# Halving classes 2, 4 and 6 instead of 2 and 5 in a pairwise-interaction kernel

## Chip, cores and metric

The kernel runs on one core of one Trainium2 chip. The metric is device time in microseconds (us) of one execution. The engines are PE (matrix), DVE (vector, "VectorE"), ACT ("ScalarE"), POOL ("GpSimd", here only the issuer of gathers) and SP (issuer of the other transfers).

## What is computed

For each of 2048 samples, 40 embedding rows of 32 numbers are looked up. Each of the 780 pairs of fields has a 32x32 matrix, and gives one number z. A small network of three layers follows.

```python
e = jnp.stack([tbl_0[ids[:, 0]], ..., tbl_39[ids[:, 39]]], axis=1)   # 2048 x 40 x 32
vi = e[:, _I_IDX, :]                       # 780 pairs i < j
vj = e[:, _J_IDX, :]
z = jnp.einsum('bke,kef,bkf->bk', vi, W, vj)
h = jnp.concatenate([z, dense_ctx], axis=1)
h = jnp.maximum(h @ W_top1 + b_top1, 0.0)  # 512
h = jnp.maximum(h @ W_top2 + b_top2, 0.0)  # 256
y = h @ W_top3
```

## The kernel before

**Tiles, slots, classes.** The batch is cut into 16 tiles of 128 samples. A tile has 25 slots (0 to 24), and a slot two pieces (s.0 and s.1): a piece is one bank of PSUM, 512 columns. The slots form seven classes: 0 (slots 0 to 3), 1 (4 to 7), 2 (8 to 11), 3 (12 to 15), 4 (16 to 19), 5 (20 to 23) and 6 (slot 24). The "second, fourth and sixth" classes of the change are those with the numbers 1, 3 and 5; in this text "the first class" is number 0.

**A piece.** PE multiplies the transposed rows of a field (`et`, or `et_hot` for four fields with small tables) by the pair matrices `w_sb` into one of three banks `a_ps` (a_of, L460) and signals `a_ready`. DVE multiplies the bank by the rows of the fields that are met, `vt`, and writes `prod` (multiply, L722 or L734), which frees the bank (`a_free`). One sample lies in each partition, so the sum over the 32 elements is still to be made. PE makes it with transposes of `prod` slices against the identity that accumulate in `z_ps` (sums_of, L476): 32 transposes for each class of 128 sums, spread over four steps. ScalarE copies the result to `zt` (L616), and PE feeds it to the first layer (top1, L493).

**A halved class.** For a class in `HALVED` the columns of `w` are laid out so that a slot's first piece holds elements 0 to 15 of both of its fields and the second piece elements 16 to 31. DVE multiplies the first piece into `prod` (L716) and the second in place in its bank (L718). Later it adds that bank to `prod` (add_halves, L745), and this add frees the bank. Such a class needs 16 transposes, not 32, and one more DVE instruction per slot. The classes 1 and 4 are halved.

**The order.** Each engine goes through one loop over steps n, one step per slot, and each piece of work stands at a step by a table. PE's step is: a_of(s.0), sums_of, sources (transposes of new rows, L404), a_of(s.1), then hot_sources, hot_values, top1, top2, top3. The sums of a class stand two to five steps behind its last slot (`SUM_AT`), so those of class 3 at steps 17 to 20, of class 4 at 21 to 24, of class 5 at steps 0 to 3 of the next tile. DVE's step is multiply(s.0), the add of the slot before if that is halved, multiply(s.1), split_low (L684). The first product of a class waits until the sums of the class that last used its half of `prod` are made.

**Rows.** POOL gathers the rows of 36 fields, one indirect DMA for each field and tile (L387), into a ring of six `raw` buffers. A tile has five groups of fields, A1, A2, B1, B2 (8 gathers each) and S1 (4). A group waits until the one six before it in the ring has been split (L684) and copied to `vt` (met_fields, L574 to L578). The gathers of A2 of the next tile thus wait for A1's copy, B2's for B1's copy. A1 and A2 are copied to `vt` at step 20, B1 at step 24, and the copy waits until the last product of an older class has been made from `vt`: class 4 of the tile before for A1 and A2, class 5 for B1 and B2 (`V_LAST`). In a halved class the "last product" is the add of its last slot. A1 for the tile after next waits for S1's copy at step 11.

Of the kernel before, what the change touches and what calls it, by code (L numbers as in the profile page):

```python
# [52 lines left out]
OWN, CROSS = (0, 2), (1, 3, 4, 5)  # L53


HALVED = (1, 4)
HALF = EMB // 2
Z_BANKS = 2

# [20 lines left out]
def k_base(s):  # L80

    k, at = CLASS_OF[s], s % 4
    if k in OWN and at > 1:
        return 64 + 28 * (at - 2)
    return 0 if k == 6 else 32 * at
# [87 lines left out]
def sums_at(n):  # L173

    out = []
    for k in range(CLASSES):
        count = 8 if k == 6 else HALF if k in HALVED else EMB
        for i, at in enumerate(SUM_AT[k]):
# [14 lines left out]
def build(nc, ids, ids_hot, tables, w, dense, w1, b1, w2, b2, w3, ident, pick, rows, out):  # L193
    with ExitStack() as ctx:
# [199 lines left out]
        def _(pe):  # L394
# [39 lines left out]
            def a_of(x):  # L434
# [6 lines left out]
                if half == 0:  # L441
# [4 lines left out]
                    for p in range(PAIRS):  # L446
                        if HOT_FROM[p] == s and t % 2 == 0:
                            pe.wait_ge(hot_in[p], 16 * (t // 2 + 1))
                halved = CLASS_OF[s] in HALVED
                at = W_AT[s] + (512 * half if halved else 0)  # L450
# [220 lines left out]
        def _(dve):  # L671
# [21 lines left out]
            def multiply(x):  # L693
# [14 lines left out]
                a = a_ps[:, x % A_BANKS]  # L708
                if k in HALVED:
                    place, column = V_B if k == 5 else V_A, column  # L710
# [27 lines left out]
            def add_halves(n):  # L738

                t, s = divmod(n, SLOTS)  # L740
                k, column, bank = CLASS_OF[s], k_base(s), (2 * n + 1) % A_BANKS
                done = sum(CLASS_OF[r] in HALVED for r in range(s))
                dve.wait_ge(half_ready, 4 * len(HALVED) * t + done + 1)
                of = prod[:, BUF_OF[k], 0:HALF, column:column + 2 * BLOCK].rearrange("p e (j i) -> p j e i", j=2)
# [4 lines left out]
            for n in range(FIRST, LAST):  # L749
# [6 lines left out]

                late = 0 < n <= END and CLASS_OF[(n - 1) % SLOTS] in HALVED
                if 0 <= n < END:
# [72 lines left out]
```

## Time and profile before

| | |
|---|---|
| runs | 1329.70, 1333.33, 1339.41 us; median 1333.33 |
| the profiled execution | 1336.0 us, of which the span 1334.2 |
| granted PE clock, mean of the span | 0.829 |
| transposes L476 into z_ps | 2,688 in two groups (2,560 and 128), 295 ns mean for the first |
| adds L745 | 128, 680 ns |
| gathers L387 | 576, 955 ns |
| HBM read | 23.31 MB, 17 GB/s over the span |

A matmul's mean duration is longer than the distance from one to the next, since matmuls overlap in the array; the distances are read from the chain of waits. A clock of 1.0 is the full 2.4 GHz, 0.5 is 1.2 GHz. "Idle before, releaser" gives the time in which an engine stood still before an instruction, and whose signal ended it; "remote" is a signal whose sender the profile could not name.

### The profile page before, as it was taken

How to read it: one execution, taken by the hardware profiler on the slowest of the kernel's cores; microseconds unless marked ns; L12 is line 12 of the kernel's file. 1: busy time of each engine (PE TensorE's matmuls, PEld its weight loads, DVE VectorE, ACT ScalarE, POOL GpSimd, SP SyncE). 2: the span in 40 equal slices, each digit the busy share in tenths (PEclk: the TensorE clock that was granted, in tenths of full speed). 3: DMA queues.
4: the chain of work that ended last, by engine and by line, in shares of the span. 5: the costliest groups of instructions: out<-in, count | busy, mean ns of one | idle time of the engine just before them, and what ended most of it. 6: DMA issues, size and time to landing. Idle time of an engine off the chain costs nothing.

```text
span 1334.2 us, 15741 instructions
## 1 busy us (share of the span) xinstructions
PE 847.8 (64%) x5920; PEld 779.6 (58%) x5920; DVE 643.9 (48%) x1035; ACT 438.5 (33%) x907; POOL 550.4 (41%) x580
## 2 busy tenths in 40 slices
PE   0215768386673857658477583866838577483998
PEld 0215667276573746647376572766738467473997
DVE  3407546164461635535255461644616355361785
ACT  4615314133241323413234131342313333142431
POOL 7772433625336253342633326343362633426100
PEclk9999868688785988868788686886958889696999
DMA  7313101111011110201101011010110211011110
GB/s 154 107 28 99 36 14 32 25 30 33 18 30 28 28 33 19 44 17 33 23 19 42 16 39 20 19 43 16 38 19 19 45 26 36 17 25 31 27 29 1
DMA packets 68468, 45.33 MB, mean 34 GB/s; under 512 B 14022, under 2 KB 65514, under 8 KB 68266
## 3 DMA queue, kind: packets, MB, share of 16 engines
q1 hardware_dynamic: 49544, 34.78, 9.7%
q0 software_dynamic: 18432, 9.47, 5.4%
q8 instruction: 47, 0.77, 0.2%
q14 instruction: 27, 0.22, 0.1%
q10 hardware_dynamic: 418, 0.09, 0.0%
HBM read 23.31 MB, written 0.01 MB: 17 GB/s over the span
## 4 chain that ended last, share of the span: by engine, by line
PE 49%; another core or an unknown queue 28%; DVE 10%; issue 8%; ACT 2%; POOL 1%; DMA 0%; DVEq 0%; ACTq 0%
PE z_ps L476 19%; PE a_ps L460 17%; PE h_ps L493 6%; DVE prod L734 4%; DVE prod L722 3%; PE t_ps L404 3%; PE h_ps L503 2%; DVE prod L745 2%; PE o_ps L419 2%; POOL raw L387 1%; ACT w_sb L547 1%; PE h_ps L511 1%; DVE prod L716 0%; DVE w_sb L679 0%
## 5 line engine op out<-in xcount | busy, mean ns | idle before, releaser
L387 POOL DMA_INDIRECT raw<-tbl_d,ids_sb x576 | 550.2, 955 | 688.9 <-ACT vt L576 249.6
L460 PE MATMUL a_ps<-w_sb,et 128*128 128x256 f32 (+3 forms) x1152 | 338.8, 376 | 406.3 <-DVE prod L734 244.0
L460 PEld LDWEIGHTS a_ps<-w_sb,et 128*128 128x128 f32 x1152 | 204.2, 219 | 445.2 <-DVE prod L734 255.1
L476 PE MATMUL z_ps<-id_sb,prod 128*128 128x128 f32 (+1 forms) x2560 | 386.0, 295 | 3.0 <-issue 2.9
L734 DVE TENSOR_TENSOR prod<-a_ps,vt 128x512 f32<-128x512 f32 (+1 forms) x256 | 162.2, 653 | 427.3 <-remote 317.5
L476 PEld LDWEIGHTS z_ps<-id_sb,prod 128*128 128x128 f32 (+1 forms) x2560 | 328.9, 152 | 14.9 <-issue 4.2
L722 DVE TENSOR_TENSOR prod<-a_ps,vt 128x512 f32<-128x512 f32 x256 | 169.0, 688 | 115.7 <-remote 49.4
L563 ACT ACTIVATE et<-t_ps 64x512 fp32r<-64x512 f32 (+1 forms) x80 | 43.4, 543 | 417.0 <-PE t_ps L404 396.3
L493 PE MATMUL h_ps<-zt,w_sb 128*128 128x128 f32 (+1 forms) x896 | 150.2, 294 | 6.8 <-issue 6.6
L493 PEld LDWEIGHTS h_ps<-zt,w_sb 128*128 128x128 f32 (+1 forms) x896 | 135.2, 209 | 9.6 <-issue 7.6
L716 DVE TENSOR_TENSOR prod<-a_ps,vt 128x512 f32<-128x512 f32 x128 | 88.1, 688 | 42.7 <-PE z_ps L476 17.2
L589 ACT ACTIVATE hot<-hot_ids,rows_sb 125x512 fp32r<-125x512 int32 x128 | 91.8, 717 | 50.0 <-remote 23.6
L718 DVE TENSOR_TENSOR a_ps<-a_ps,vt 128x512 f32<-128x512 f32 x128 | 88.7, 693 | 29.8 <-PE a_ps L460 15.9
L404 PE MATMUL t_ps<-id_sb,hl 128*128 128x128 f32 x288 | 55.2, 319 | 66.0 <-DVE hl L684 49.3
L616 ACT ACTIVATE zt<-z_ps 128x128 f32<-128x128 f32 (+2 forms) x112 | 30.6, 275 | 173.1 <-PE z_ps L476 158.8
L745 DVE TENSOR_TENSOR prod<-a_ps,prod 128x512 f32<-128x512 f32 x128 | 87.0, 680 | 0.0
L596 ACT ACTIVATE hot<-hot 125x512 fp32r<-125x512 f32 x128 | 80.7, 631 | 3.8
L404 PEld LDWEIGHTS t_ps<-id_sb,hl 128*128 128x128 f32 x288 | 39.6, 164 | 70.8 <-issue 40.2
L460 PE MATMUL a_ps<-w_sb,et_hot 128*128 128x256 f32 (+2 forms) x256 | 71.8, 352 | 0.2 <-DVE prod L745 0.2
L574 ACT ACTIVATE vt<-raw 128x256 f32<-128x256 f32 (+1 forms) x80 | 49.0, 613 | 55.4 <-DVE prod L745 30.6
L419 PE MATMUL o_ps<-hot,table 125*64 125x256 f32 x256 | 57.4, 309 | 0.5 <-ACT et_hot L602 0.5
L555 ACT ACTIVATE hl<-raw 128x256 fp32r<-128x256 f32 (+1 forms) x80 | 30.7, 384 | 57.4 <-PE t_ps L404 43.8
(30 smaller groups left out, 446.9 us busy)
## 6 DMA issues: line engine op xcount, KB each, us to landing
et<-et SPq DMA_DIRECT2D x128, 128.0 KB
raw<-tbl_d,ids_sb POOLq DMA_INDIRECT x576
w_sb<-w_d SPq DMA_DIRECT2D x40, 128.0 KB
hot_ids<-ids_hot_d SPq DMA_DIRECT2D x16, 250.0 KB
et_hot<-et_hot SPq DMA_DIRECT2D x16, 128.0 KB, 2.2
et<-et SPq DMA_DIRECT2D x32, 64.0 KB
w_sb<-w_top_d SPq DMA_DIRECT2D x1, 1792.0 KB
w_sb<-w_d SPq DMA_DIRECT2D x10, 112.0 KB
```

The costliest lines, as they stand in the source:

```text
L387: pool.indirect_dma_start(out=raw[:, q % RAWS, i, :], out_offset=None, in_=tables[f], in_offset=bass.IndirectOffsetOnAxis(ap=ids_sb[:, t / ...
L404: last = nc.tensor.transpose(t_ps[:, u, :], pair, id_sb[:])
L419: last = mm(o_ps[0:64, i, :], of.bitcast(F32R), hot[0:PART, unit % HOT_RING, i, :].bitcast(F32R), start=k == 0 and i == 0, stop=k == PARTS ...
L460: last = mm(a_ps[:, bank, column % 512:column % 512 + width], of.bitcast(F32R), w_sb[:, at:at + width].bitcast(F32R), start=True, stop=Tru ...
L476: last = mm(z_ps[0:rows, c % Z_BANKS, 0:P], of, id_sb[:], is_transpose=True, start=e == 0, stop=e == count - 1, skip_group_check=True)
L493: last = mm(h_ps[:, o, :], w1_sb[0:rows, k, P * o:P * o + P], zt[0:rows, k, :], start=k == 0 and o == 0, stop=k == CLASSES - 1, skip_group ...
L589: copy(hot[0:PART, unit % HOT_RING].bitcast(F32R), hot_ids[0:PART], ACT.Abs, bias=rows_sb[0:PART, k:k + 1]).then_inc(hot_distance, 1)
L716: tt(to, a, of, ALU.mult).then_inc(a_free[x % A_BANKS], 1)
L718: tt(a, a, of, ALU.mult).then_inc(half_ready, 1)
L722: last = tt(prod[:, BUF_OF[k], :, column:column + BLOCK], a.rearrange("p (e i) -> p e i", e=EMB), vt[:, :, place:place + BLOCK], ALU.mult)
L734: last = tt(to.rearrange("p e (j i) -> p j e i", j=count), of.rearrange("p j (e i) -> p j e i", e=EMB), windows(place, count, width), ALU. ...
L745: tt(of, a_ps[:, bank].rearrange("p (j e i) -> p j e i", j=2, e=HALF), of, ALU.add).then_inc(a_free[bank], 1)
```

## The change

One tuple names the halved classes. Class 4 becomes full, classes 3 and 5 become halved. The host's layout of `w` follows the same tuple, as do the count of elements in sums_at and the count of waits in add_halves.

```diff
-HALVED = (1, 4)
+HALVED = (1, 3, 5)
```

The instructions of POOL, ACT and SP stay the same and in the same order. PE's order stays too; what changes is how many matmuls a piece has and how many transposes a step. The first place is PE from step 19 of a middle tile to step 21: the end of class 4, and the start of class 5. `et` and `et_hot` tell whose field the piece is, `t_ps` are the transposes of new rows. Before:

```order
L404 MATMUL t_ps<-id_sb,hl 128x128 x4
L460 MATMUL a_ps<-w_sb,et_hot 128x256 x2
L493 MATMUL h_ps<-zt,w_sb 128x128 x2
L460 MATMUL a_ps<-w_sb,et 128x512
L476 MATMUL z_ps<-id_sb,prod 128x128 x8
L460 MATMUL a_ps<-w_sb,et 128x512
L419 MATMUL o_ps<-hot,table 64x256 x2
L493 MATMUL h_ps<-zt,w_sb 128x128 x2
L460 MATMUL a_ps<-w_sb,et 128x512
L476 MATMUL z_ps<-id_sb,prod 128x128 x4
```

After:

```order
L404 MATMUL t_ps<-id_sb,hl 128x128 x4
L460 MATMUL a_ps<-w_sb,et_hot 128x512
L493 MATMUL h_ps<-zt,w_sb 128x128 x2
L460 MATMUL a_ps<-w_sb,et 128x256 x2
L476 MATMUL z_ps<-id_sb,prod 128x128 x4
L460 MATMUL a_ps<-w_sb,et 128x256 x2
L419 MATMUL o_ps<-hot,table 64x256 x2
L493 MATMUL h_ps<-zt,w_sb 128x128 x2
L460 MATMUL a_ps<-w_sb,et 128x256 x2
L476 MATMUL z_ps<-id_sb,prod 128x128 x8
```

Step 20 has 4 transposes in place of 8 (class 3 is halved), step 21 has 8 in place of 4 (class 4 is full), and the matmuls of class 5 are two of 256 columns in place of one of 512.

The second place is DVE from class 5 to the end of the tile. The `prod_s` rows are slot 24. Before, the class is full, and its seven rows in one follow the add that ends class 4:

```order
L745 TENSOR_TENSOR prod<-a_ps,prod 128x2x16x16 [waits half_ready]
L722 TENSOR_TENSOR prod<-a_ps,vt 128x32x16 [waits a_ready] x7
L684 TENSOR_TENSOR hl<-raw,hl 128x8x32 [waits h_split]
L734 TENSOR_TENSOR prod_s<-a_ps,vt 128x4x32x4 [waits v_ready,hot_v_ready,z_summed,a_ready]
L734 TENSOR_TENSOR prod_s<-a_ps,vt 128x4x32x3 [waits a_ready]
```

After, from the last slot of the class on:

```order
L716 TENSOR_TENSOR prod<-a_ps,vt 128x2x16x16 [waits a_ready]
L745 TENSOR_TENSOR prod<-a_ps,prod 128x2x16x16 [waits half_ready]
L718 TENSOR_TENSOR a_ps<-a_ps,vt 128x512 [waits a_ready]
L684 TENSOR_TENSOR hl<-raw,hl 128x8x32 [waits h_split]
L734 TENSOR_TENSOR prod_s<-a_ps,vt 128x4x32x4 [waits v_ready,hot_v_ready,z_summed,a_ready]
L745 TENSOR_TENSOR prod<-a_ps,prod 128x2x16x16 [waits half_ready]
L734 TENSOR_TENSOR prod_s<-a_ps,vt 128x4x32x3 [waits a_ready]
```

The last add of class 5 now stands behind the first product of slot 24. It is the signal that B1's and B2's copies to `vt` wait for.

## Rows read from the trace of the kernel before

**Rows 1.** The page: busy time of the engines, and the chain that ended last

```profile
PE 847.8 (64%) x5920; PEld 779.6 (58%) x5920; DVE 643.9 (48%) x1035; ACT 438.5 (33%) x907; POOL 550.4 (41%) x580
...
PE 49%; another core or an unknown queue 28%; DVE 10%; issue 8%; ACT 2%; POOL 1%; DMA 0%; DVEq 0%; ACTq 0%
```

**Rows 2.** Stretches: length, then busy PE, PEld, DVE, ACT, POOL; PEclk, DMA share, GB/s

```profile
560.40:641.80 81.40, 54.08 (x374) 49.91 (x374) 38.24 (x65) 25.04 (x55) 32.99 (x35) 0.79 0.14 29
...
1278.00:1320.70 42.70, 40.88 (x337) 38.48 (x335) 36.58 (x60) 8.72 (x27) 0.00 (x0) 1.00 0.07 17
```

**Rows 3.** Timeline of POOL over two bursts of gathers

```profile
606.48 0.94 POOL L387 DMA_INDIRECT raw<-tbl_d,ids_sb  x1 [12.73 <-ACT vt L578]
...
615.21 0.94 POOL L387 DMA_INDIRECT raw<-tbl_d,ids_sb  x1 [0.30 <-issue]
635.66 0.94 POOL L387 DMA_INDIRECT raw<-tbl_d,ids_sb  x1 [19.51 <-ACT vt L576]
...
664.41 0.94 POOL L387 DMA_INDIRECT raw<-tbl_d,ids_sb  x1 [0.30 <-issue]
```

**Rows 4.** List of waits: total us, times, longest us

```profile
POOL raw L387 <- ACT vt L576: 249.6, 15, 19.6
```

**Rows 5.** Timeline of DVE over the long burst

```profile
634.84 3.40 DVE L722 TENSOR_TENSOR prod<-a_ps,vt 128x512 f32<-128x512 f32 x5
...
641.30 0.57 DVE L734 TENSOR_TENSOR prod_s<-a_ps,vt 128x384 f32<-128x384 f32 x1 [2.08 <-PE a_ps L460]
641.80 0.67 DVE L734 TENSOR_TENSOR prod<-a_ps,vt 128x512 f32<-128x512 f32 x1
649.90 0.69 DVE L734 TENSOR_TENSOR prod<-a_ps,vt 128x512 f32<-128x512 f32 x1 [7.43 <-remote]
652.70 0.69 DVE L734 TENSOR_TENSOR prod<-a_ps,vt 128x512 f32<-128x512 f32 x1 [2.11 <-PE a_ps L460]
668.79 1.90 DVE L734 TENSOR_TENSOR prod<-a_ps,vt 128x512 f32<-128x512 f32 x3 [15.40 <-remote]
```

**Rows 6.** Timeline of PE and DVE around the burst of 8

```profile
614.55 0.50 PE L460 MATMUL a_ps<-w_sb,et 128*128 128x512 f32 x1 [1.44 <-issue]
...
614.89 1.03 PE L476 MATMUL z_ps<-id_sb,prod 128*120 128x128 f32 x8
...
618.08 2.48 DVE L722 TENSOR_TENSOR prod<-a_ps,vt 128x512 f32<-128x512 f32 x4 [3.59 <-remote]
```

**Rows 7.** Stretches of one tile, columns as in rows 2

```profile
618.10:622.20 4.10, 3.37 (x15) 3.17 (x16) 2.47 (x4) 1.12 (x3) 0.00 (x0) 0.50 0.08 20
622.20:632.30 10.10, 10.10 (x81) 9.99 (x81) 7.81 (x14) 3.23 (x7) 0.00 (x0) 0.90 0.13 33
...
635.70:669.50 33.80, 11.83 (x80) 10.58 (x77) 6.76 (x11) 6.52 (x14) 22.64 (x24) 0.74 0.11 20
```

**Rows 8.** Chain of waits around slot 20: start us, us, what

```profile
629.95 0.44 PE t_ps L404 x4
...
631.31 0.89 PE z_ps L476 x8
```

**Rows 9.** Timeline of ScalarE and PE around slot 20

```profile
630.42 0.59 ACT L563 ACTIVATE et<-t_ps 64x512 fp32r<-64x512 f32 x1 [1.81 <-PE t_ps L404]
...
633.63 0.50 PE L460 MATMUL a_ps<-w_sb,et 128*128 128x512 f32 x1 [0.78 <-DVE prod L745]
633.67 0.67 ACT L574 ACTIVATE vt<-raw 128x256 f32<-128x256 f32 x1 [2.05 <-DVE prod L745]
```

**Rows 10.** Groups of instructions by form

```profile
L745 DVE TENSOR_TENSOR prod<-a_ps,prod 128x512 f32<-128x512 f32 x128 | 87.0, 680 | 0.0
```

**Rows 11.** Timeline of DVE in the last tile

```profile
1299.94 3.15 DVE L722 TENSOR_TENSOR prod<-a_ps,vt 128x512 f32<-128x512 f32 x5 [1.02 <-PE z_ps L476]
...
1306.02 0.69 DVE L716 TENSOR_TENSOR prod<-a_ps,vt 128x512 f32<-128x512 f32 x1 [0.49 <-PE z_ps L476]
...
1313.81 0.69 DVE L722 TENSOR_TENSOR prod<-a_ps,vt 128x512 f32<-128x512 f32 x1 [0.93 <-PE z_ps L476]
```

## The prediction

> **What bounds the kernel now.** The page comes first [rows 1]. PE is busy 64% of the span, DVE 48%, and POOL, which only issues gathers, 41%. No engine is full, and the chain that ended last puts 28% down to "another core or an unknown queue" on a kernel of one core. So the question is what happens in that 28%.
>
> The stretches of the trace answer it [rows 2]. A middle tile takes 81.4 us, with 54 us of PE and 38 us of DVE in it. The last tile, beside which POOL issues nothing, takes 42.7 us for nearly the same work. Half of each middle tile is therefore lost in some way that has to do with the gathers. POOL's own timeline [rows 3] shows when they run: in every middle tile a burst of 8 (from 606.48, the last issued at 615.21), one of 24 (from 635.66, the last at 664.41), and a third of 4 soon after it. That is one gather every 1.25 us (28.75 us for 23 steps). The long burst starts when ScalarE has copied A1's rows to vt, which the list of waits counts 15 times [rows 4], and that copy waits for the fifth class to be multiplied.
>
> DVE's timeline over the long burst is the row to read slowly [rows 5]. Up to about 3.6 us after its start, products follow each other without a gap. Then DVE waits 2.08, 7.43, 2.11 and 15.40 us and runs again freely only at 668.79, 3.4 us after the last gather has been issued (664.41 + 0.94). PE's matmuls for these products stand in the trace long before, so what is late is the signal from PE that they are done. I read it so: while a burst lasts, PE's signals arrive late, a few per burst, whatever PE and DVE have to do. In the burst of 8 the same wait lasts until 618.08 [rows 6]. So 33.8 us for the long burst [rows 7] and 11.6 us for the short one (606.48 to 618.08) are set by POOL, in a tile of 81.4, and the work that fits in them is small: 11.83 us of PE in the 33.8. The change can gain only in the other 35 us, or by fitting more or less work into the bursts.
>
> **The change, part by part.**
>
> *Transposes.* A halved class sums 16 slices, not 32. The third halved class takes 16 transposes from each tile. Eight take 0.89 us on the chain at full clock [rows 8], 0.11 each: 1.78 us a tile. None of it is in the long burst on balance. Before, PE does two steps of 4 transposes (steps 23, 24) and three of 8 (0 to 2) between the burst's start and DVE's release, 32 in all. After, it does three steps of 8 (22 to 24, the fifth class is full now) and two of 4, again 32. So the 16 come out of the stretch outside, above all from steps 17 to 20, where PE is busy 10.10 of 10.10 us and DVE only 7.81 [rows 7]: PE sets the pace there, and less PE work is less time. Gain: 1.8 us.
>
> *The stall behind a halved class.* A halved slot frees its second bank only by the add, which stands behind the next slot's product. Where the class ends, that product waits for sums of an older class. PE sat idle 0.78 us for it at 633.63 [rows 9]. With the fifth class full this falls away. It moves behind the fourth class, where PE has a matmul pair and top1 at half clock (PEclk 0.50 in 618.1 to 622.2 [rows 7]) to fill it. Gain: 0.8 us.
>
> *Adds.* 64 more adds of 0.68 us [rows 10] are 44 us of DVE. In the fourth class's slots they lie in the burst of 8 where DVE waits anyway, in the sixth's mostly in the first 3.6 us of the long burst. Their cover is PE's own time: a halved slot with 8 transposes a step has some 1.8 us of each engine. If all of them came on the path they would cost those 44 us; zero is the other bound. The last tile shows a part of that: without gathers a halved class takes 7.8 us (1306.02 to 1313.81), a full one 6.1 (1299.94 to 1306.02) [rows 11], so three halved classes make its slots 1.7 us longer. Its closing 16 transposes, eight of 0.89 twice, give 1.8 back. Net for the last tile: 0.
>
> *Where the long burst lies.* Its trigger is no longer the add behind slot 20's first product but the last product of slot 19. ScalarE has to copy et first, so the copies to vt move up to it. I work this out from the end of slot 19's t_ps (630.39 on the chain [rows 8]): the burst now starts 5.3 us later, at 635.66. It would start 3.3 us later: two ScalarE copies to et (0.59 each) and two to vt (0.67) are 2.5 us, and 0.8 us pass before POOL's first gather, as in 633.67 + 1.2 to 635.66 [rows 3, 9]. PE is then half a slot earlier in its program and DVE one slot. In the 3.6 free us a halved class advances 4 pieces, as the full one did, but in DVE's pace; then the same handful of late signals. DVE is released one slot earlier in the tile (at slot 0's second half and not slot 1's). Work in the burst shrinks by a piece and what goes with it, half a slot. Five products in 3.40 us [rows 5] are 0.68 each and 1.4 a slot of two, so this costs 0.7 us. The bounds: nothing, or a slot at half clock, 2.8 us. I take 0.7, as most of that work falls into time that is at full clock anyway.
>
> *The burst of 8.* Here the change hurts. The fourth class (slots 12 to 15) is now halved. Bank 13.1 was freed by its own product and PE went on to slot 15's matmul at 614.55 and its 8 transposes, all inside the burst [rows 6]. Now it is freed by the add behind 14.0, which comes at 618.08. PE has one bank less ahead, and this matmul and the 8 transposes move behind the release: 0.24 + 0.89 us, plus 0.7 us for the add that comes first: 1.8 us, of which 0.2 is taken off since PE's clock returns at about the same time and finds more work left. In tiles where the late signals come one by one the product before comes sooner and I get 0.6 to 1.2. I take 1.1. Bounds: 0, where PE is ahead anyway, and 3.6, a further late signal like the one of 3.59 us shown [rows 6].
>
> The sum for a middle tile is -1.8 - 0.8 + 0.7 + 1.1 = -0.8 us. Tiles 1 to 14 have both bursts: 14 x -0.8 = -11.2 us. The profiled execution took 1336.0 us (its span 1334.2), so it would come to 1324.8. It lies 2.7 above the median of the runs, 1333.33, which is 0.2%. I name 1322 for the median.
>
> **Rivals.** *The whole gain.* The late signals are not tied to the gathers, or the lost run-ahead costs nothing. Then 1.8 + 0.8 = 2.6 us is saved in each of 14 tiles, 36 us: 1336 - 36 = 1300, 1297 for the median. For it speaks that PE holds the largest shares of the chain after the unknown [rows 1]. Against it, DVE's release comes 3.4 us after a burst's last gather, in the long one, and 1.9 us in the short one. The Trainium skill bears on this: "SBUF — State Buffer", section "Who interferes with whom", says that DMA never contends with a compute engine and that PE never waits on anyone. By that rule PE's signals could not be late because of gathers, and this rival would be the forecast. The rows of the long burst speak the other way, though they don't show the path.
>
> *The halved class costs a signal (slower).* In the burst of 8, bank 13.1 waits for signal 14.0 and then the add. If a late signal more is needed in each tile for slots 12 to 15, the price is 3.6 us, not 1.1: +1.7 us a tile net, +24 us, 1357. The same in the long burst (the add of slot 23 stands behind 24.0's product and holds PE's matmuls for slot 0) adds 2.1 us a tile (the 2.11 of rows 5): 1386. It decides from 0.8 us a tile. For it: each late signal lets one or two products pass, so the run-ahead counts most just there. Against it: in rows 6 all three outstanding products are released at once, at 618.08.
>
> *Nothing moves.* Savings outside the bursts are given back by less work inside them: 1329 to 1345. For it: the sum is small beside its terms.
>
> *Split burst.* B2's gathers need B1's vt copy, which now waits for slot 23's add. If 24.0's signal came over 17 us into the burst, POOL would stop after 16 gathers. Before, the sixth class is done 2.6 us in, and the second product after the first gap (641.80) comes 6.1 us in [rows 5]. Under 0.05; it would cost 3 us a tile.
>
> **How the numbers follow.** The forecast as worked out (1310 to 1329) has 0.40, the whole gain (1285 to 1310) 0.20, nothing moves (1329 to 1345) 0.17, a further late signal (over 1345) 0.23. Leaving out the lower third of the gain case and the upper half of the slow one gives 1295 to 1355. One per cent, about what a measurement of this kernel can tell from no change, is 1320 to 1347: half of the forecast's own range lies below it, so faster 0.40 (0.20 + 0.20), same 0.37 (0.20 + 0.17), slower 0.23.
>
> **What would show it.** L476 has 2,432 matmuls in place of 2,688 and L745 192 in place of 128. Long bursts still count 24 gathers and DVE is released 34 us after their start, now at the second product of slot 0. The middle tile is about 80.6 us. PE's idle wait for L745 near slot 21 is gone, and its wait in the burst of 8 for slot 15's matmul ends at the release. The forecast is wrong if the burst of 8 costs over 2 us more, if the long one ends a further piece earlier, or if the release no longer follows the gathers.

## The result

| | before | after |
|---|---|---|
| median of 10 runs each | 1337.18 us | 1359.85 us |
| lowest to highest | 1329.70 to 1343.50 | 1354.19 to 1364.97 |
| the profiled execution | 1336.0, span 1334.2 | 1362.16, span 1360.4 |
| granted PE clock, mean of the span | 0.829 | 0.816 |

The ratio after to before is 1.0168, with a 95% interval of 1.0139 to 1.0196. The kernel is slower by 1.7%, some 23 us. The forecast was 1322.

The page of the kernel after begins with busy time by engine; its second line here is the chain that ended last:

```profile
PE 822.3 (60%) x5792; PEld 756.6 (56%) x5792; DVE 680.4 (50%) x1099; ACT 437.0 (32%) x907; POOL 550.7 (40%) x580
...
PE 41%; another core or an unknown queue 27%; DVE 20%; issue 9%; POOL 1%; DMA 1%; ACT 0%; DVEq 0%; SPq 0%; ACTq 0%
```

Against [rows 1], PE is busy 25.5 us less and DVE 36.5 us more. PE has lost 8 points of the chain and DVE has won 10. POOL's 550 us are as they were, and the unknown share is nearly so (28% then, 27% now). The groups show the counts that were forecast; with the 128 transposes of `prod_s` the second comes to 2,432:

```profile
L745 DVE TENSOR_TENSOR prod<-a_ps,prod 128x512 f32<-128x512 f32 x192 | 130.5, 680 | 0.0
L476 PE MATMUL z_ps<-id_sb,prod 128*128 128x128 f32 (+1 forms) x2304 | 357.0, 297 | 0.1
```

**Where the 26 us of span went.** POOL's timeline divides the middle of the kernel into 13 periods, each from the start of one 24-gather burst to the next. Everything before the first lasts as long as it did (146.3 us before, 146.1 after). The 13 periods take 82.58 us each, not 80.99: 20.7 us. What follows the start of the last long burst takes 140.8 us in place of 135.1: 5.7 us.

**Which stretch of the tile.** This table holds means over the bursts, worked out from the timelines of POOL and DVE. Columns 2 to 4 are times from the start of the burst of 8 to DVE's first product of slots 16 and 20, and to the long burst's start; the fifth is from there to the next burst of 8. A tuple in brackets names the halved classes of an experiment below, and "add first" is one of the edits there. (1, 3, 4) and (1, 4, 5) ran on a chip where the kernel before takes 1347 us, the other rows come from chips where it takes 1334 to 1337, so a few tenths between those rows can be the chip's; the ratios given with the experiments are each from one chip.

| kernel, halved classes | to 16.0 | to 20.0 | to long burst | long to next 8 | period |
|---|---|---|---|---|---|
| before (1, 4) | 14.5 | 24.2 | 27.6 | 53.2 | 80.99 |
| after (1, 3, 5) | 16.4 | 24.8 | 26.6 | 55.8 | 82.58 |
| (1, 3, 4) | 16.9 | 25.7 | 29.1 | 53.4 | 82.58 |
| (1, 4, 5) | 14.8 | 24.5 | 27.9 | 53.1 | 81.32 |
| before, add first | 14.0 | 23.8 | 25.7 | 52.6 | 78.42 |
| (1, 3, 4), add first | 15.6 | 24.1 | 26.3 | 52.4 | 78.71 |
| after, add first | 15.4 | 23.5 | 25.3 | 55.1 | 80.42 |

Class 3 takes 1.9 us more to get through, and between slots 16 and 20 it gives back 1.3. The long burst starts sooner, and what follows it takes longer by more.

**The burst of 8, seen close.** This is the kernel after, timeline of DVE, PE and POOL (start us, busy us, engine, line, operation, in brackets the idle time and its releaser), cut to the rows that decide:

```profile
616.05 0.94 POOL L387 DMA_INDIRECT raw<-tbl_d,ids_sb  x1 [11.63 <-ACT vt L578]
...
621.94 0.69 DVE L716 TENSOR_TENSOR prod<-a_ps,vt 128x512 f32<-128x512 f32 x1 [0.72 <-PE a_ps L460]
...
622.55 0.68 DVE L745 TENSOR_TENSOR prod<-a_ps,prod 128x512 f32<-128x512 f32 x1
623.29 0.51 PE L460 MATMUL a_ps<-w_sb,et 128*128 128x256 f32 x2 [2.09 <-issue]
...
624.79 0.94 POOL L387 DMA_INDIRECT raw<-tbl_d,ids_sb  x1 [0.30 <-issue]
627.59 0.70 DVE L718 TENSOR_TENSOR a_ps<-a_ps,vt 128x512 f32<-128x512 f32 x1 [4.36 <-remote]
...
628.80 0.68 DVE L745 TENSOR_TENSOR prod<-a_ps,prod 128x512 f32<-128x512 f32 x1
...
629.53 0.79 PE L460 MATMUL a_ps<-w_sb,et 128*128 128x256 f32 x2 [4.63 <-DVE prod L745]
...
635.13 0.69 DVE L722 TENSOR_TENSOR prod<-a_ps,vt 128x512 f32<-128x512 f32 x1 [1.93 <-PE z_ps L476]
```

The first add shown (622.55) is slot 12's. Only then does PE make slot 14's matmul, at 623.29, 7.2 us into the burst. In the kernel before this bank is freed by its own product, and PE has the matmul done earlier, 611.50 - 606.48 = 5.0 us in:

```profile
611.50 0.51 PE L460 MATMUL a_ps<-w_sb,et 128*128 128x512 f32 x1
```

The release comes as before, 11.5 us into the burst and 1.9 us after its last gather (11.6 in [rows 6]). But it finds DVE at the second product of slot 13, where before it found DVE at 14.0. Slot 15's matmul, which [rows 6] show at 614.55, follows the add at 628.80, 13.5 us in. The stretches show what that costs (length, then busy PE, PEld, DVE, ACT, POOL; PEclk, DMA share, GB/s):

```profile
616.00:627.60 11.60, 6.63 (x54) 5.65 (x52) 3.91 (x7) 2.68 (x6) 7.55 (x8) 1.00 0.23 45
627.60:635.10 7.50, 5.57 (x24) 5.38 (x25) 4.47 (x7) 1.21 (x4) 0.00 (x0) 0.58 0.05 12
635.10:645.30 10.20, 9.76 (x75) 8.90 (x75) 8.33 (x14) 5.12 (x11) 0.00 (x0) 0.97 0.17 43
645.30:679.20 33.90, 12.24 (x78) 10.67 (x76) 8.09 (x14) 6.58 (x14) 22.67 (x24) 0.66 0.13 23
```

From the release to slot 16.0 it now takes 7.5 us with PE at a granted clock of 0.58 (between its levels of 1.2 and 2.4 GHz, mostly at the lower); in [rows 7] the like stretch is 4.1 us at 0.50. So 3.4 us more in this tile, and slot 16.0 comes 1.9 us later in the mean. The long burst, the fourth row, is 33.9 us long, against 33.8 in [rows 7], with 12.24 us of PE in it against 11.83.

This is the seventh of 14 bursts of 8, and not all are like it. In five of them the last late signal finds DVE at 13.1, where before it found 14.0, and slot 16.0 comes 2.6 us later. In eight it finds DVE at 14.1 in both kernels, and slot 16.0 still comes 1.7 us later. The next burst, from 699.64, is one of these eight:

```profile
711.16 0.70 DVE L718 TENSOR_TENSOR a_ps<-a_ps,vt 128x512 f32<-128x512 f32 x1 [2.99 <-PE a_ps L460]
...
713.11 0.50 PE L460 MATMUL a_ps<-w_sb,et 128*128 128x512 f32 x1 [3.27 <-DVE prod L745]
```

Slot 16's matmul takes the bank of 14.1, and the add that frees it stands behind 15.0. So this matmul comes 1.95 us after the start of 14.1's product. In the same tile of the kernel before, where the product itself frees the bank, it is 0.75 us (700.67 - 699.92). The bank's wait thus costs in either kind of tile, at one matmul or at another.

**The long burst.** DVE of the kernel after, over two tiles:

```profile
655.18 0.68 DVE L745 TENSOR_TENSOR prod<-a_ps,prod 128x512 f32<-128x512 f32 x1
670.03 0.57 DVE L734 TENSOR_TENSOR prod_s<-a_ps,vt 128x384 f32<-128x384 f32 x1 [14.17 <-remote]
674.33 0.69 DVE L734 TENSOR_TENSOR prod<-a_ps,vt 128x512 f32<-128x512 f32 x1 [3.73 <-issue]
679.27 2.42 DVE L734 TENSOR_TENSOR prod<-a_ps,vt 128x512 f32<-128x512 f32 x4 [4.25 <-remote]
...
737.69 0.68 DVE L745 TENSOR_TENSOR prod<-a_ps,prod 128x512 f32<-128x512 f32 x1
758.83 0.57 DVE L734 TENSOR_TENSOR prod_s<-a_ps,vt 128x384 f32<-128x384 f32 x1 [20.47 <-remote]
```

Its bursts start at 645.34 and 725.01, so the releases come 33.9 and 33.8 us in. They find DVE at slot 0's second piece in one tile and at slot 24's second piece in the other. Over the 14 long bursts it is 24.1 in every second one (7 times), and 0.1 (4), 0.0 (2) or 1.0 (1) in the others, with the release 33.2 to 34.0 us in. Before, it was slot 1's second piece in 12 of 14, as in [rows 5], and one or two pieces further in the others.

### The profile page after: what moved, and what is told of

Read it like the earlier page. It is cut to its first block, busy times and chain, and to the rows that moved or that the text cites. A ratio compares the mean times of both kernels' runs of the same rounds, so it can differ in the third digit from the quotient of the medians.

```text
span 1360.4 us, 15549 instructions
## 1 busy us (share of the span) xinstructions
PE 822.3 (60%) x5792; PEld 756.6 (56%) x5792; DVE 680.4 (50%) x1099; ACT 437.0 (32%) x907; POOL 550.7 (40%) x580
## 4 chain that ended last, share of the span: by engine, by line
PE 41%; another core or an unknown queue 27%; DVE 20%; issue 9%; POOL 1%; DMA 1%; ACT 0%; DVEq 0%; SPq 0%; ACTq 0%
PE a_ps L460 15%; PE z_ps L476 14%; DVE prod L745 5%; PE h_ps L493 5%; DVE prod L716 5%; DVE a_ps L718 3%; DVE prod L734 3%; PE t_ps L404 2%; PE o_ps L419 2%; PE h_ps L503 2%; DVE w_sb L679 1%; POOL raw L387 1%; DVE prod_s L734 1%; DVE prod L722 1%
## 5 line engine op out<-in xcount | busy, mean ns | idle before, releaser
L460 PE MATMUL a_ps<-w_sb,et 128*128 128x256 f32 (+3 forms) x1280 | 349.7, 362 | 471.6 <-issue 205.9
L460 PEld LDWEIGHTS a_ps<-w_sb,et 128*128 128x128 f32 x1280 | 222.7, 219 | 509.8 <-issue 217.9
L476 PE MATMUL z_ps<-id_sb,prod 128*128 128x128 f32 (+1 forms) x2304 | 357.0, 297 | 0.1
L476 PEld LDWEIGHTS z_ps<-id_sb,prod 128*128 128x128 f32 (+1 forms) x2304 | 294.4, 152 | 6.8 <-issue 2.8
L718 DVE TENSOR_TENSOR a_ps<-a_ps,vt 128x512 f32<-128x512 f32 x192 | 133.1, 693 | 106.5 <-PE a_ps L460 67.9
L716 DVE TENSOR_TENSOR prod<-a_ps,vt 128x512 f32<-128x512 f32 x192 | 131.9, 687 | 67.0 <-PE z_ps L476 18.6
L734 DVE TENSOR_TENSOR prod_s<-a_ps,vt 128x512 f32<-128x512 f32 (+1 forms) x32 | 20.2, 630 | 287.2 <-remote 265.7
L745 DVE TENSOR_TENSOR prod<-a_ps,prod 128x512 f32<-128x512 f32 x192 | 130.5, 680 | 0.0
L722 DVE TENSOR_TENSOR prod<-a_ps,vt 128x512 f32<-128x512 f32 x128 | 87.5, 688 | 45.1 <-PE z_ps L476 24.4
L589 ACT ACTIVATE hot<-hot_ids,rows_sb 125x512 fp32r<-125x512 int32 x128 | 91.7, 716 | 38.7 <-remote 23.8
```

What stands on the lines that cost most here:

```text
L460: last = mm(a_ps[:, bank, column % 512:column % 512 + width], of.bitcast(F32R), w_sb[:, at:at + width].bitcast(F32R), start=True, stop=Tru ...
L476: last = mm(z_ps[0:rows, c % Z_BANKS, 0:P], of, id_sb[:], is_transpose=True, start=e == 0, stop=e == count - 1, skip_group_check=True)
L589: copy(hot[0:PART, unit % HOT_RING].bitcast(F32R), hot_ids[0:PART], ACT.Abs, bias=rows_sb[0:PART, k:k + 1]).then_inc(hot_distance, 1)
L716: tt(to, a, of, ALU.mult).then_inc(a_free[x % A_BANKS], 1)
L718: tt(a, a, of, ALU.mult).then_inc(half_ready, 1)
L722: last = tt(prod[:, BUF_OF[k], :, column:column + BLOCK], a.rearrange("p (e i) -> p e i", e=EMB), vt[:, :, place:place + BLOCK], ALU.mult)
```

## The experiments

Twelve kernels ran in three groups; each ratio is to the kernel before on the same chip, with its 95% interval.

**1. The classes one at a time.** Two other tuples of halved classes. (1, 3, 4) is the change without moving class 4 to 5; (1, 4, 5) halves a third class away from the burst of 8.

```diff
-HALVED = (1, 3, 5)
+HALVED = (1, 3, 4)
```

> Classes 1, 3 and 4 halved: the fourth class's halving alone, class 4 stays halved, class 5 full. By my prediction's terms: -1.8 us a tile for 16 transposes less in steps 17 to 20, +1.1 for the burst of 8, the long burst as before: 14 x -0.7 = -10 us, 1327 us (ratio 0.992). By the reading that halving the fourth class costs a late signal in the burst of 8: +1.8 us a tile, 1362 us (ratio 1.018), and the long burst to the next burst of 8 unchanged at 53.2 us. By the reading that the loss sits in the long burst, this kernel is not slower than before, and the kernel after's loss is all class 4 and 5.

```diff
-HALVED = (1, 3, 5)
+HALVED = (1, 4, 5)
```

> Classes 1, 4 and 5 halved: class 5 alone is added to the kernel before. Budget theory: from the start of the long burst to DVE's release PE completes a fixed number of matmul instructions, about 56, whatever they are (before 53 to 56, after 58 to 62 counted to the last piece), and each halved piece is two of them. Steps 21 to 24 have 4 transposes (class 4 halved), so the release comes at slot 1 or 2 of the next tile and the way to the burst of 8 is as short as before or shorter: 52 to 53.5 us; kernel 1320 to 1337 us. Theory that a halved class in the long burst costs in itself (bank held for the add, DVE's extra instruction): the release comes at slot 24 or 0 as in the kernel after, 55 to 57 us to the burst of 8, kernel 1355 to 1375 us.

(1, 3, 4) took 1367.09 us, ratio 1.0160 (1.0108 to 1.0213). (1, 4, 5) took 1345.35 us, ratio 0.9998 (0.9977 to 1.0019). So the whole loss comes with class 3, and a third halved class at 5 costs nothing and gains nothing. Moving class 4 to 5 on top of class 3 nets zero within the intervals: the ratios are 1.0168 and 1.0160, and both periods are 82.58. In the table the zero is made of two larger parts: -2.5 us from the burst of 8 to the long one, +2.4 behind it. The same pattern as in the kernel after stands in (1, 3, 4), burst of 8 from 621.30:

```profile
628.57 0.51 PE L460 MATMUL a_ps<-w_sb,et 128*128 128x256 f32 x2 [2.12 <-issue]
...
632.90 0.70 DVE L718 TENSOR_TENSOR a_ps<-a_ps,vt 128x512 f32<-128x512 f32 x1 [4.38 <-remote]
...
634.84 0.80 PE L460 MATMUL a_ps<-w_sb,et 128*128 128x256 f32 x2 [4.65 <-DVE prod L745]
...
640.44 0.69 DVE L716 TENSOR_TENSOR prod<-a_ps,vt 128x512 f32<-128x512 f32 x1 [1.93 <-PE z_ps L476]
```

Again slot 14's matmul comes 7.3 us in, and slot 15's 1.9 us after the release.

**2. The gathers left out.** Both kernels with the first gathers alone, so that every later tile computes on old rows.

```diff
 if q >= RAWS:
-    pool.wait_ge(l_split, q - RAWS + 1)
-    pool.wait_ge(v_ready, q - RAWS + 1)
-for i in range(GROUP_SIZE[g]):
-    f = GROUP * g + i
+    continue
+for i in range(GROUP):
+    f = (GROUP * g + i) % GATHERED
```

> The kernel before, with the gathers of all tiles but the first left out: POOL fills the six buffers once and every later tile works on those rows, so the output is not the reference's. Nothing else is changed. If the gathers make PE's signals late (my reading), a middle tile falls from 81 us to about the 43 us of the last tile, and the kernel to 1337 - 14 x 38 - some 25 us of the start = about 780 us. If the late signals have nothing to do with the gathers, tiles stay near 75 to 81 us and the kernel above 1230 us.

> The kernel after with the gathers of all tiles but the first left out (output is not the reference's), the partner of the same edit on the kernel before, which took 0.623 of before, 837.5 us where before took 1347. By my reading the loss of three halved classes arises beside gathers: without them both kernels agree within 1% (0.617 to 0.629 of before). If the third class costs DVE time in itself, this one is slower by up to 14 x 1.7 = 24 us: 0.64.

The kernel before took 837.51 us, ratio 0.6232 (0.6208 to 0.6256), and the kernel after 849.54 us, ratio 0.6362 (0.6328 to 0.6397). Busy time and chain of the kernel before without gathers:

```profile
PE 729.0 (88%) x5920; PEld 683.2 (82%) x5920; DVE 641.5 (77%) x1035; ACT 437.7 (53%) x907; POOL 51.6 (6%) x52
...
PE 71%; DVE 7%; ACT 4%; DMA 4%; issue 3%; ACTq 0%; DVEq 0%
```

and of the kernel after without gathers:

```profile
PE 722.7 (85%) x5792; PEld 672.2 (79%) x5792; DVE 674.1 (79%) x1099; ACT 435.9 (51%) x907; POOL 51.1 (6%) x52
...
PE 55%; DVE 26%; ACT 5%; issue 4%; DVEq 0%; ACTq 0%
```

The "unknown queue" is gone from the chain, and so are 500 us. The late signals come with the gathers; that is settled. (The 780 us expected took every tile for the last one; the others take 47.0 us in the mean and not 43.) The second finding is that the change costs time even here, against the expectation. The two medians are 12 us apart, but on two chips; by the two ratios it would be 17 us. From one slot 24.1 to the next the traces give 47.0 us in the mean before and 48.0 after, so 1.0 us a tile. DVE's share of the chain goes from 7% to 26%. PE alone did not set the pace in the tiles without gathers, and so probably not between the bursts either, as I had worked it out.

**3. The add ahead of the next product.** If the bank's wait for the add is what hurts, it is cured by making the add before the next slot's first product and not behind it, so that it waits for no signal of PE.

```diff
-if 0 <= n < END:
-    multiply(2 * n)
 if late:
     add_halves(n - 1)
+if 0 <= n < END:
+    multiply(2 * n)
```

> The kernel after with one thing moved: the add of a halved slot stands ahead of the next slot's first product, not behind it. If the kernel after loses because a halved slot's second bank waits for the next slot's signal (run-ahead of PE), this frees bank 13.1 in the burst of 8 some 4 us sooner: slot 15's matmul and transposes go back into the burst, 1.5 to 2.4 us a tile are won, and the kernel lies near 1.000 (0.995 to 1.005) of before. If it loses because each halved piece is two matmul instructions, or because DVE has more to do, the ratio stays at 1.015 to 1.02; the add then also waits for its own product's result, which could add 0.1 us to each of 192 adds, 19 us, ratio up to 1.03.

> The kernel before with the add ahead of the next slot's first product, the same edit that took the kernel after from 1.017 to 0.9935. If the late bank costs only where a halved class lies in or beside a burst of gathers (class 3 in the burst of 8, class 5 in the long one), the kernel before, whose halved classes 1 and 4 lie outside, gains little: 0.0 to 0.6 us a tile, ratio 0.992 to 1.000. If the order of the add is worth something in every halved class, this kernel gains two thirds of the 2.3%: ratio 0.985.

> Classes 1, 3, 4 halved with the add first; with the add last this set ran at 1.016 of before. If the 2.4 us by which slot 16 came later behind the burst of 8 are the late bank of class 3, 1.5 to 2.4 us a tile come back: ratio 0.988 to 1.000. If they are mostly DVE's extra instruction (8 products and 4 adds in four slots), under 0.8 us comes back: ratio over 1.006.

After with add first: 1327.45 us, ratio 0.9935 (0.9903 to 0.9967). Before with add first: 1297.92 us, 0.9737 (0.9684 to 0.9789). (1, 3, 4) with add first: 1303.76 us, 0.9788 (0.9739 to 0.9836). Burst of 8 of after with add first, from 599.26:

```profile
602.98 0.69 DVE L745 TENSOR_TENSOR prod<-a_ps,prod 128x512 f32<-128x512 f32 x1
...
603.73 0.50 PE L460 MATMUL a_ps<-w_sb,et 128*128 128x256 f32 x2 [0.16 <-DVE prod L745]
...
607.93 0.70 DVE L718 TENSOR_TENSOR a_ps<-a_ps,vt 128x512 f32<-128x512 f32 x1 [3.55 <-remote]
...
610.82 0.69 DVE L716 TENSOR_TENSOR prod<-a_ps,vt 128x512 f32<-128x512 f32 x1 [1.47 <-PE a_ps L460]
...
614.69 1.28 DVE L722 TENSOR_TENSOR prod<-a_ps,vt 128x512 f32<-128x512 f32 x2
```

Slot 14's matmul is now 4.5 us into the burst, not 7.2. Product 13.1 passes 8.7 us in, while gathers are still issued, and the last late signal, 11.6 us in, finds DVE at 14.0 and not at 13.1. Slot 16.0 starts after 15.4 us. The comparison that isolates class 3 is (1, 3, 4) against (1, 4), once with each order. With the add behind, class 3 costs 82.58 - 80.99 = 1.6 us a tile, of which 1.5 have come by slot 20. With the add first it costs 78.71 - 78.42 = 0.3, all of it by slot 20. So the order of the add is 1.3 us of the 1.6. By the medians, each pair on one chip, class 3 costs 1.4 and 0.4 us a tile (19.7 and 5.8 us over 14 tiles), which is 1.0 of 1.4.

The last tile, beside which nothing is gathered, tells whether these 1.3 us belong to the gathers. There class 3 lengthens the way from one slot 24.1 to the next from 43.2 to 45.2 us with the add behind, and from 41.3 to 42.9 with the add first. So 2.0 us become 1.6, and the order is worth 0.3 of class 3's price, not 1.3. The products 12.0 and 16.0 of the last tile, (1, 3, 4) with the add first:

```profile
1267.28 0.69 DVE L716 TENSOR_TENSOR prod<-a_ps,vt 128x512 f32<-128x512 f32 x1 [1.02 <-PE z_ps L476]
...
1275.01 0.68 DVE L716 TENSOR_TENSOR prod<-a_ps,vt 128x512 f32<-128x512 f32 x1
```

and the kernel before with the add first:

```profile
1264.90 3.15 DVE L722 TENSOR_TENSOR prod<-a_ps,vt 128x512 f32<-128x512 f32 x5 [1.01 <-PE z_ps L476]
...
1270.98 0.69 DVE L716 TENSOR_TENSOR prod<-a_ps,vt 128x512 f32<-128x512 f32 x1 [0.49 <-PE z_ps L476]
```

The halved class takes 7.7 us and the full one 6.1, as with the add behind. What add first gains there, 1.9 us even in the kernel before, it gains in other classes.

That add first would gain more in the kernel before than in the one after, 2.6% against 2.3%, was not expected. Of its 2.6 us a tile only 0.4 come by slot 20; 1.5 are the trigger of the long burst (class 4's last add no longer stands behind 20.0: 3.4 us from 20.0 to the burst become 1.9), and 0.6 lie behind it. The kernel after has that trigger early by itself. So with add first, moving class 4 to 5 is no longer free: 80.42 against 78.71.

**4. More matmul instructions, no adds.** A halved class also issues a piece as two matmuls of 256 columns. Here class 3 of the kernel before does that and nothing else.

```diff
-last = mm(a_ps[:, bank, column % 512:column % 512 + width], ...)
+step = width // 2 if CLASS_OF[s] == 3 else width
+for c in range(0, width, step):
+    last = mm(a_ps[:, bank, column % 512 + c:column % 512 + c + step], ...)
```

> The kernel before, where each matmul of class 3 (512 columns) is issued as two of 256 columns into the same bank: 128 more matmul instructions in 16 tiles, nothing else, no halving, no add. If the number of PE's instructions in the burst of 8 is what costs in the halved class, this alone costs 1 us or more of the 2.4 us by which slot 16 came later: ratio 1.008 or more. If it is the bank and the add, the cost is below 0.3 us a tile, ratio 0.998 to 1.004.

1341.71 us, ratio 1.0042 (1.0010 to 1.0074): about a quarter of the loss, 0.4 us a tile, and by the upper end of the interval not half of it. To slot 16.0 it takes 15.1 us, not 14.5.

**5. Less work inside the long burst.** Class 5's transposes are moved from steps 0 to 3, eight each, to sixteen in step 2 and sixteen in step 3 (the expectation words these counts loosely); in a second kernel class 4's too, from steps 21 to 24 to steps 21 and 22.

```diff
+SUM_AT[5] = [27, 27, 28, 28]
```

> The kernel before with class 5's 32 transposes at steps 2, 2, 3, 3 (8, 8, 16 in all: step 2 has 8, step 3 has 24 or so by the table 27, 27 is none but 27, 28, 28) rather than 8 in each of steps 0 to 3: the same work, but 16 transposes leave the long burst. Budget theory (a fixed number of matmul instructions completes in a burst): with 16 instructions fewer in front of them the pieces advance further, DVE's release comes at slot 2.1 to 3.1 and not 1.1. Theory of a fixed number of late signals or pieces: the release stays at 1.1. On the time: the deferred transposes stand after the release and cost what they save, so within 1% of before by both.

```diff
+SUM_AT[4], SUM_AT[5] = [21, 21, 22, 22], [27, 27, 28, 28]
```

> The kernel before with class 4's 16 transposes 8 each in steps 21 and 22 and class 5's 32 transposes 16 each in steps 2 and 3 of the next tile, so that steps 23 to 1, the heart of the long burst, hold none. The kernel with class 5's moved alone ran at 0.988 of before, with DVE's products further on (slot 2.0 at 28.8 us after the burst's start and not 33.9). Budget theory: 8 more transposes leave the burst, products advance by another slot, 0.5 to 1 us a tile, ratio 0.975 to 0.985. If that gain had another source, for instance the free steps 0 and 1 alone, the ratio stays at 0.985 to 0.992.

The first took 1327.20 us, ratio 0.9876 (0.9834 to 0.9918), the second 1318.78, ratio 0.9876 (0.9822 to 0.9930): no further gain. DVE of the first, over a burst that starts at 632.60:

```profile
641.34 0.69 DVE L735 TENSOR_TENSOR prod<-a_ps,vt 128x512 f32<-128x512 f32 x1 [2.21 <-remote]
642.79 0.69 DVE L735 TENSOR_TENSOR prod<-a_ps,vt 128x512 f32<-128x512 f32 x1 [0.75 <-PE a_ps L461]
648.47 0.63 DVE L735 TENSOR_TENSOR prod<-a_ps,vt 128x448 f32<-128x448 f32 x1 [5.00 <-remote]
666.85 0.62 DVE L735 TENSOR_TENSOR prod<-a_ps,vt 128x448 f32<-128x448 f32 x1 [17.75 <-remote]
```

The release is 34.2 us in, nearly as ever, but DVE has got to slot 2.1 by then (slots 2 and 3 have 448 columns), a slot further than in [rows 5]. Slot 2.0 comes 28.8 us into the burst in the mean, against 33.9. I had expected a time within 1% of before; it gained 1.2%. What passes before the release is therefore not fixed in slots. It depends on which PE work stands between them, and work taken out from between lets more slots through. In the second kernel slot 2.0 comes sooner still, 24.3 us in, but the release finds DVE at 2.1 again, and the ratio is no better.

**6. Both cures on the change, and on the better tuple.** Add first and both moves of transposes together, on (1, 3, 5) and on (1, 4, 5).

> The kernel after with the add first, and with the transposes of class 4 in steps 21 and 22 (16 each) and of class 5 in steps 2 and 3 (8 each), none in steps 23 to 1. In the kernel after DVE is released from the long burst only at slot 24 or 0, since 8 transposes a step stand before the pieces. Budget theory: with these 16 to 24 instructions out of the burst the pieces advance one to two slots further and the way from the long burst to the burst of 8 falls from 55 us to 52.5 to 54; ratio 0.972 to 0.985 of before. If the release is bound to pieces or to DVE's work and not to PE's instructions, it stays at 55 us and the ratio near 0.993.

> Classes 1, 4, 5 halved (alone 1.000 of before), with the add first and the transposes of class 4 in steps 21 and 22 (8 each) and of class 5 in steps 2 and 3 (8 each). The class that lies in the burst of 8 stays full, and the long burst holds the fewest transposes of all. Expected to be the fastest: 0.970 to 0.980. If the third halved class brings nothing here either, it stays where the kernel before with the same transposes moved is, 0.988.

On (1, 3, 5): 1334.85 us, ratio 1.0013 (0.9986 to 1.0040). That is worse than add first alone (0.9935), where I expected a gain. There class 4 is full, so sixteen of its transposes now stand in step 22, which lies in the first microseconds of the burst. DVE, in a burst that starts at 631.30:

```profile
643.40 0.69 DVE L735 TENSOR_TENSOR prod_s<-a_ps,vt 128x512 f32<-128x512 f32 x1 [3.38 <-remote]
652.53 0.57 DVE L735 TENSOR_TENSOR prod_s<-a_ps,vt 128x384 f32<-128x384 f32 x1 [8.44 <-issue]
```

Slot 24.0 comes 12.1 us into the burst, 24.1 after 21.2. In the mean 23.0 is 7.2 us in and 24.0 16.5; with add first alone they are 4.0 and 11.3. What steps 0 and 1 no longer hold seems to be used up by that. The period is only 0.2 us longer than with add first alone (80.63), so 3 us in 13 of them. Of the 8 us between the two spans the rest lies before the first of these periods (2.9 us) and behind the last (2.4); why, I don't know.

On (1, 4, 5): 1285.90 us, ratio 0.9643 (0.9593 to 0.9693), the fastest of all, 5.2% below the kernel after:

```profile
PE 846.7 (66%) x5792; PEld 772.2 (60%) x5792; DVE 684.9 (53%) x1099; ACT 437.6 (34%) x907; POOL 550.2 (43%) x580
```

## Why the prediction was wrong

**The step that failed is "The burst of 8", and with it the size of the transposes' gain.** The prediction put class 3 at -1.8 + 1.1 = -0.7 us a tile. (1, 3, 4) measures +1.6. Two terms are off, and by the first one the sign that the prediction had named, over 2 us more in the burst of 8, came in.

- *The lost run-ahead, forecast 1.1 (bounds 0 and 3.6).* To slot 16.0 it is +2.4 us in (1, 3, 4) and +1.9 in the kernel after. I followed one bank, 13.1. The bank of 12.1 is held in the same way, and its add stands behind 13.0 inside the burst, so slot 14's matmul was late too; and so is the bank of 14.1, for slot 16's. In five of 14 tiles the release then found DVE at 13.1 and not at 14.0, and more products were left for half clock. The loss was counted once where it happens at every halved slot. The add-first runs show the wait as the cause: it is 1.3 us of the 1.6 beside gathers, and 0.3 in the last tile. How a late matmul of slot 14 holds back the signal of 13.1, whose own matmul came 3.9 us into the burst as before, no run shows; with that matmul earlier, the signal came earlier.
- *Transposes of class 3, forecast -1.8.* Slots 16 to 20 gained 9.7 - 8.9 = 0.8 us in (1, 3, 4). Of the rest 0.5 went to the stall behind the halved class, which the prediction priced at nothing: 16.0 to 17.0 went from 1.6 to 2.2 us (16.9 to 19.0 in (1, 3, 4)). The last tile of the kernel after shows the trade-off clean:

```profile
1302.97 0.59 DVE L734 TENSOR_TENSOR prod_s<-a_ps,vt 128x384 f32<-128x384 f32 x1 [0.34 <-PE a_ps L460]
...
1325.85 0.69 DVE L716 TENSOR_TENSOR prod<-a_ps,vt 128x512 f32<-128x512 f32 x1 [1.03 <-PE z_ps L476]
...
1333.64 0.69 DVE L722 TENSOR_TENSOR prod<-a_ps,vt 128x512 f32<-128x512 f32 x1 [0.94 <-PE z_ps L476]
...
1340.08 0.69 DVE L716 TENSOR_TENSOR prod<-a_ps,vt 128x512 f32<-128x512 f32 x1 [0.50 <-PE z_ps L476]
...
1348.37 0.58 DVE L734 TENSOR_TENSOR prod_s<-a_ps,vt 128x384 f32<-128x384 f32 x1
```

Class 3 takes 7.8 us, as the halved class in [rows 11] does, and class 4, now full, 6.4. From one slot 24.1 to the next it is 45.4 us. The same two products in the kernel before lie 43.2 us apart:

```profile
1277.53 0.58 DVE L734 TENSOR_TENSOR prod_s<-a_ps,vt 128x384 f32<-128x384 f32 x1 [0.53 <-PE a_ps L460]
...
1320.74 0.58 DVE L734 TENSOR_TENSOR prod_s<-a_ps,vt 128x384 f32<-128x384 f32 x1 [0.15 <-PE a_ps L460]
```

That is +2.2. From there to the end of the span it is 12.0 us and not 13.5, -1.5. The last tile nets +0.7, where 0 was forecast. The runs without gathers agree: 1.0 us more from one slot 24.1 to the next, and again 1.5 less behind the last.

These figures don't add to the 1.3 us of the bank's wait. Beside gathers part of DVE's extra time falls into the burst, where DVE waits anyway; how much, these runs don't separate.

**The slower rival came true in its size.** It said 1357 (measured 1359.85), +1.7 us a tile (+1.6), and decided by the bank that waits for signal and add. Its picture, a further late signal between release and work, was not what the trace shows: between the release and slot 16.0 there is no such wait, and DVE stands one product earlier when the release comes, in the tile shown. So the size agrees by luck. Its price came from the 3.59 us wait in [rows 6]. The argument I held against it, that all three outstanding products are released at once, was read in a kernel where slot 15's first piece was already among them. With class 3 halved they are 13.1, 14.0 and 14.1, as PE had not been able to start slot 15's.

**What held.**

- *The gathers cause the waits.* Leaving them out gives 837.51 us. The whole-gain rival (1297) falls. The Trainium skill, in "SBUF — State Buffer", section "Who interferes with whom", says that DMA never contends with a compute engine and that PE waits on nobody. As a rule on memory ports it is not tested here, but the forecast that one would draw from it, no cost from the gathers, is off by 500 us.
- *The long burst lasts as long whatever is in it,* 33.9 us to the release, as in [rows 7]. DVE is about one slot earlier in the tile when it comes: at 0.1, as forecast, in some tiles, at 24.1 in half of them, one slot earlier still.
- *Moving class 4 to class 5 nets nothing:* forecast -0.8 + 0.7 = -0.1, measured 0.0, with -0.7 for the stall behind slot 20 (20.0 to 21.0 took 1.9 us, now 1.2) against 0.8. The burst follows slot 20.0 by 1.8 us and not 3.4, so 1.6 sooner, where 2.0 had been worked out.
- *No split burst.* All 14 bursts of the kernel after count 24 gathers, though 24.0's product now comes 10.2 us into the burst in the mean, against 2.9 before.
- *The 44 us of adds are mostly covered,* but by 0.7 to 1.0 us a tile less than I took.

**What stays open.** Why PE's signals come late beside gathers, the runs don't show; they show when, and that what gets through depends on PE's work in between. Nor is it shown why add first gains 0.6 us behind the long burst in the kernel before. (1, 5) alone wasn't tried, and add first with the gathers left out neither; the last tile stands in for it.

## What to carry to other kernels

An instruction that frees a shared buffer counts by where it stands in its queue, not by its length: an add of 0.68 us behind a product that waited for a late signal held one matmul back by 2 us and kept another out of the burst. Placing the adds ahead of those products took 2.3% off this kernel, and 2.6% off the kernel before. When a stretch is set by something outside (here a burst of gathers), list all that must have been issued before it begins, follow every buffer through it, and keep the work beside it in the form that runs furthest ahead; the same halving is free two classes later. And "PE is busy 10.10 of 10.10" prices PE's savings only if the other engine's time, after the change, stays well below it.

## What the runs showed of the hardware

Beside one indirect gather every 1.25 us, each 0.94 us of POOL, DVE waited up to 20 us for signals of matmuls that the trace shows as done, and without gathers the chain holds no such wait: 1347 us against 838 on one chip. In the bursts shown in full the release came 1.9 us after the last of 8 gathers, before and after, and 3.4 (before) to 4.3 us (after) behind the last of 24. A 512-column product with an operand in PSUM and an add of the same size both take 0.68 to 0.69 us and follow each other every 0.60 to 0.68 us. And splitting 4 slots' matmuls in two, eight more instructions a tile with the same columns, cost 0.4%, in and around a burst where PE is busy 7.8 of 11.6 us in the kernel before.
